# Local attention: order of ScalarE's work in a head pair, and where the softmax reciprocal is spread

### What is the reference?

```python
def _layer(x, wqkv, qs, ksc, wo, lg, lb, w1, b1, w2, b2):
    h = shift_token(x)
    q, k, v = jnp.split(h @ wqkv, 3, axis=-1)      # then to heads
    q = l2norm(q) * qs
    k = l2norm(k) * ksc
    q, k = rotary_xpos(q, k)
    o = local_attention(q, k, v)                   # back from heads
    x = x + o @ wo
    h = shift_token(x)
    ...                                            # layer norm
    a, g = jnp.split(h @ w1 + b1, 2, axis=-1)
    return x + (a * gelu(g)) @ w2 + b2

def local_attention(q, k, v):
    ...
    sim = jnp.einsum('bhwid,bhwjd->bhwij', bq, bk)
    sim = jnp.where(mask, -jnp.finfo(sim.dtype).max, sim)
    attn = jax.nn.softmax(sim, axis=-1)
    out = jnp.einsum('bhwij,bhwjd->bhwid', attn, bv)
```

### Which lines change?

In each group ScalarE now does both exponentials of group g+1 first, then the flipped copy of g, and then all its dense steps; before, the second exponential stood behind the flipped copy and the first dense step. Among the dense steps the feature copy now comes ahead of the norms. The first two value copies move from the ends of dense steps 4 and 8 to the start of groups 1 and 2. On VectorE the reciprocal of the four sums of each row is written to a new tile of four columns, `RS`, and a copy then spreads it to the 256 columns of `RC`; before, the reciprocal itself read the sums spread to 256 columns.

```diff
@@ -211,6 +211,7 @@
         SC = sb("SC", [128, 2, HEADS])
         NB = sb("NB", [128, 2, 2, 2])
         LS = sb("LS", [128, 2, 2, 2])
+        RS = sb("RS", [128, 2, 2, 2])
         RC = sb("RC", [128, 4, 128])
         P = sb("P", [128, 4, 384])
         PT = shared("layers", [128, 2, 512])
@@ -222,6 +223,7 @@
         f_sim = sem("f_sim")
         f_nb = sem("f_nb")
         f_exp = sem("f_exp")
+        f_rs = sem("f_rs")
         f_rc = sem("f_rc")
         f_p = sem("f_p")
         f_ptp = sem("f_ptp")
@@ -1110,23 +1112,23 @@
                     gelus(k)
                 if item(k, h, 1):
                     squares(k, *item(k, h, 1))
+                if item(k, h, 7):
+                    features(k, *item(k, h, 7))
                 if item(k, h, 3):
                     norms(k, *item(k, h, 3))
-                if item(k, h, 7):
-                    features(k, *item(k, h, 7))
-                if k.pre and h in (4, 8, 14, 30):
-                    values(k, (4, 8, 14, 30).index(h))
+                if k.pre and h in (14, 30):
+                    values(k, (14, 30).index(h) + 2)
 
             def act_slot(k):
                 for g in range(8):
+                    if k.pre and g in (1, 2):
+                        values(k, g - 1)
                     if k.heads(g + 1):
                         exponentials(k, *k.heads(g + 1), 0)
+                        exponentials(k, *k.heads(g + 1), 1)
                     if k.heads(g):
                         flipped_act(k, *k.heads(g))
-                    act_dense(k, 4 * g)
-                    if k.heads(g + 1):
-                        exponentials(k, *k.heads(g + 1), 1)
-                    for h in range(4 * g + 1, 4 * g + 4):
+                    for h in range(4 * g, 4 * g + 4):
                         act_dense(k, h)
 
             def layers_act(ph):
@@ -1365,8 +1367,10 @@
 
             def reciprocals(k, m, g):
                 k.wait_ge(f_exp, 16, 2 * g + 2, slot=m)
-                v.reciprocal(RC[:, 2 * (g % 2):2 * (g % 2) + 2, :].rearrange("p t (r d) -> p t r d", r=2),
-                             LS[:, g % 2, :, :].unsqueeze(3).to_broadcast([128, 2, 2, DH])).then_inc(f_rc, 1)
+                v.reciprocal(RS[:, g % 2, :, :], LS[:, g % 2, :, :]).then_inc(f_rs, 1)
+                k.wait_ge(f_rs, 8, g + 1, slot=m)
+                v.tensor_copy(RC[:, 2 * (g % 2):2 * (g % 2) + 2, :].rearrange("p t (r d) -> p t r d", r=2),
+                              RS[:, g % 2, :, :].unsqueeze(3).to_broadcast([128, 2, 2, DH])).then_inc(f_rc, 1)
 
             def flipped_dve(k, m, g):
                 k.wait_ge(f_ptp, 16, 2 * g + 2, slot=m)
```

### What does the profiler show before the change?

The page is one execution under the profiler, slowest core; times in us unless marked ns, Lnnn a source line. Parts: engine busy times, 40 slices in busy tenths (PEclk is TensorE's granted clock), DMA queues, the critical chain, the costliest instruction groups (busy, mean ns, idle before and its releaser), DMA issues. The chain is left out here.

```text
span 3163.5 us, 44621 instructions
## 1 busy us (share of the span) xinstructions
PE 2507.0 (79%) x12492; PEld 1338.3 (42%) x12492; DVE 2454.7 (78%) x5574; ACT 1977.9 (63%) x4833; POOL 1207.6 (38%) x1052
## 2 busy tenths in 40 slices
PE   7999688888888888866767667667888888888887
PEld 3555345445444444422222222223444545444444
DVE  2333388888888888848988989987888888888886
ACT  3444266666656665658777776765666666665664
POOL 1222232233332322228777777763333232223220
PEclk9999799999999999978888898898999999999999
DMA  2000000000000000000000000000000000000000
GB/s 116 1 0 0 1 1 1 1 1 1 1 1 1 1 0 0 1 0 1 1 1 1 0 1 0 0 1 1 1 1 1 0 1 1 1 8 4 4 4 11
DMA packets 1942, 13.50 MB, mean 4 GB/s; under 512 B 192, under 2 KB 192, under 8 KB 1216
## 3 DMA queue, kind: packets, MB, share of 16 engines
q1 hardware_dynamic: 1728, 11.24, 0.9%
HBM read 9.14 MB, written 2.10 MB: 4 GB/s over the span
## 5 line engine op out<-in xcount | busy, mean ns | idle before, releaser
L488 POOL TENSOR_TENSOR arena<-arena 128x512 f32<-128x512 f32 x256 | 325.1, 1270 | 1179.9 <-DVE arena L1439 1179.9
L1368 DVE RECIPROCAL RC<-LS 128x256 f32<-128x256 f32 x256 | 446.9, 1746 | 1.7 <-ACT P L1048 1.5
L514 POOL TENSOR_TENSOR arena<-arena 128x512 f32<-128x512 f32 x256 | 329.0, 1302 | 121.1 <-ACT arena L1208 117.8
L1076 ACT ACTIVATE arena<-psum 128x512 f32<-128x512 f32 x256 | 152.7, 596 | 313.0 <-PE psum L789 312.7
L492 POOL TENSOR_TENSOR arena<-arena,SC 128x512 f32<-128x512 f32 x256 | 267.3, 1044 | 197.6 <-DVE SC L1450 196.9
L1054 ACT ACTIVATE arena<-psum 128x512 f32<-128x512 f32 x256 | 152.6, 596 | 282.4 <-PE psum L699 270.2
L789 PE MATMUL psum<-rest,HA 128*128 128x512 f32 x512 | 277.3, 624 | 55.0 <-DVE arena L1439 55.0
L1525 DVE TENSOR_TENSOR_SCAN arena<-arena,psum 128x512 f32<-128x512 f32 x256 | 310.9, 1214 | 3.2
L740 PE MATMUL psum<-HN,rest 128*128 128x512 f32 (+1 forms) x384 | 217.8, 676 | 113.2 <-ACT arena L1091 79.5
L875 PE MATMUL psum<-BS,tabs 96*128 96x512 bf16 x384 | 143.4, 434 | 202.8 <-DVE arena L1525 201.2
L944 PE MATMUL psum<-arena,first 128*128 128x512 f32 x512 | 284.5, 644 | 11.6 <-POOL arena L505 11.2
(11 more groups left out here) (220 smaller groups left out, 6024.5 us busy)
## 6 DMA issues: line engine op xcount, KB each, us to landing
rest<-in_rest SPq DMA_DIRECT2D x1, 4183.0 KB, 22.5
X<-in_x SPq DMA_DIRECT2D x1, 2048.0 KB, 10.5
out<-X SPq DMA_DIRECT2D x8, 256.0 KB, 2.0
first<-in_first SPq DMA_DIRECT2D x1, 1445.5 KB, 6.1
tabs<-in_tabs SPq DMA_DIRECT2D x1, 1248.0 KB, 13.1
```

The source lines that it names most:

```text
L488: nc.gpsimd.tensor_tensor(CQ[:, part, :], CQ[:, part, :], SQN[:, part, :], ALU.add).then_inc(f_rope, 1)
L514: nc.gpsimd.tensor_tensor(WU[:, k % DEEP, :], RG[:, k % DEEP, :], U[t.j % 2][:, k % 2, :], ALU.mult).then_inc(m_wu, 1)
L1368: v.reciprocal(RC[:, 2 * (g % 2):2 * (g % 2) + 2, :].rearrange("p t (r d) -> p t r d", r=2), LS[:, g % 2, :, :].unsqueeze(3).to_broadcast( ...
```

### How long did it take before?

| what | value |
|---|---|
| three timed runs | 3,165.91, 3,171.33, 3,173.92 us |
| the profiled execution, and its span | 3,165.32 us, 3,163.5 us |
| TensorE matmul, busy | 2,507.0 us, 79% of the span |
| VectorE, busy | 2,454.7 us, 78% |
| ScalarE, busy | 1,977.9 us, 63% |
| GpSimd, busy | 1,207.6 us, 38% |
| mean granted TensorE clock | 0.944 of full speed |

### Faster or slower?

Faster: a run takes 5.1% less time than it did.

The kernel after takes 3,008.09 us, median of four runs (3,005.98 to 3,010.46), against 3,169.84 us before: the ratio is 0.949, with a 95% interval of 0.9473 to 0.9506. That is 162 us less. The profiled execution took 3,008.1 us with a span of 3,006.3 us. The granted TensorE clock is 0.939 of full speed where it was 0.944 in the profiled execution of the kernel before, so the clock gave nothing.

What follows compares the result with a forecast made beforehand. The prediction took TensorE to become the limit of the attention stretches, its 1,579 us at 93% busy giving 1,700 us instead of 1,910 us. With the rest unchanged, 3,171 - 210 = about 2,960 us, range 2,905 to 3,035 us.

Steps and rivals of the forecast that it cites:

- the sum: Whole kernel: 3,171 us less 210 us in the two attention stretches, about 2,960 us; the rest untouched.
- VectorE gains most: Attention stretches: cheaper reciprocal plus copy removes 1.1 us of VectorE's 6.3 us a group, 280 us in all.
- strongest way to slower: Attention groups: freed VectorE time only lengthens its weighted-values wait, late norms cost 0.2 us a group: 3,220 us; slower 0.02.
- TensorE waits for the feature copy, and the second exponential and the norms ahead of it move away: Attention stretches: TensorE's largest idle, 83 us in the first, some 165 us in both; both steps leave the copy's way.
- That wait should mostly go: Attention stretches: most of TensorE's some 165 us wait for the feature copy disappears.
- Its waits for gelus, norms and value copies stay: Attention stretches: these TensorE waits remain once TensorE is the limit; no size given for them.
- TensorE at 93% busy: Attention stretches: 1,579 us floor at 93% busy gives 1,700 us, 210 less; at 90% 155 less, at 96% 265 less.
- Matmul time, forecast to stay: Attention stretches: TensorE's busy time of 1,579 us taken as its floor after the change.
- The rival that late norms start the clip, GpSimd and the transposes later: Attention groups: norms behind the feature copy delay these steps; part of the 0.2 us a group, 3,220 us case; slower 0.02.

### Why the range held and half of the reasoning did not

The main cause of the measured gain of 162 us is the new order of ScalarE's steps, which shortens TensorE's waits for ScalarE's two copies out of the PSUM bank that transposes, value projection and hidden layer share. The feature copy takes out the transposed queries and keys, the value copy the projected values. TensorE's waits for them fell from 168.3 and 43.4 us to 69.4 us and nothing. With the new order alone the kernel took 3,034.3 us against 3,172.4 us for the kernel before on the same chip. With the new reciprocal alone it took 3,168.0 us, a ratio of 0.9986 with an interval of 0.9971 to 1.0002, so no gain that can be told from none.

- **The time.** The forecast was 2,960 us, between 2,905 and 3,035 us; 3,008 us lies inside, 48 us above the middle. The direction was right. That the number came so near is in part luck: two gains that were not in the sum, the wait for the value copies and 28 us less matmul time, made up for much of the idle time that was forecast to go and stayed. With the value copies alone put back the kernel took 3,058.9 us, outside the range.
- **"VectorE gains most" (wrong as a cause).** The price was nearly right: the prediction took 0.65 us for what replaces the 1.75 us reciprocal, and it is 0.17 + 0.29 us; it put VectorE's need at 1,340 us, and it was busy 1,362 us. But nearly all of that engine's freed time was off the path. With the reciprocal alone VectorE was busy 290 us less in the attention stretches, and these were no shorter; its wait for the weighted values went from 178 to 361 us. TensorE lost 12.5 us of idle time, and its matmuls took 12.5 us more at a lower granted clock (0.97 against 0.99 in the first stretch). The prediction had named this as half of its strongest way to slower, that the freed time only lengthens VectorE's wait, and for this part by itself it is what happened. Once the order is changed, the cheap reciprocal is worth 26 us (3,034.3 to 3,008.1), since the wide one then held TensorE for 34.3 us.
- **TensorE waits for the feature copy, and the second exponential and the norms ahead of it move away (right).** The waits fell from 168.3 to 69.4 us. With the second exponential put back into its old place the kernel took 3,052.7 us, and with the norms put back ahead of the copy 3,028.7 us, both against 3,008.1 us; moving the exponential alone on the kernel before gave 3,104.3 us, 69 us less than the kernel before. The exponential did go into the time in which ScalarE waited for the flip, and that wait fell from 270.2 to 46.2 us.
- **"That wait should mostly go" (mis-sized).** Of 168 us in 124 waits, 69 us in 66 waits stayed. Where TensorE's next matmul in its list writes the bank that the copy is still to empty, no order of ScalarE takes the copy's 0.6 us and the hand-overs away. One such wait is 0.78 us with the copy started at once, and the 38 waits of the value projection that stayed are 0.79 us each. The 28 waits of the hidden layer are 1.41 us each. In one of them the transposes ended at 489.23 us, and the copy started only at 490.01 us, behind ScalarE's exponentials and flipped copy. So some 18 us of the 69 us (28 times 0.63 us, an estimate) is not the bare hand-over.
- **"Its waits for gelus, norms and value copies stay" (wrong twice).** The wait for the value copies, 43.4 us, went to zero; with them put back into their old place the kernel took 3,058.9 us, 51 us more. The wait for gelus grew from 27.9 to 41.6 us, because the norms now stand between the feature copy and the gelus; with the norms ahead of the copy again it was 27.0 us. The trace of before had the value copy's wait, and the diff moved the copies, but the prediction did not join the two.
- **TensorE at 93% busy (the term that missed).** No row stood behind the 93%. 1,573.8 us busy in 1,782 us is 88%. The forecast let TensorE's idle time in the stretches fall by 210 us, from 331 to 121 us; it fell by 130 us, from 338 to 208 us. That is 80 us short. Matmul time, forecast to stay, fell by 28 us, and 4 us more went outside the stretches, which leaves the miss of 48 us.
- **The rival that late norms start the clip, GpSimd and the transposes later (did not come).** The transposes' wait for GpSimd is 7.5 us after against 8.2 us before. The late norms do cost something, but at the gelus, 14.6 us of waits. With the norms ahead of the feature copy again the kernel is 20.6 us slower, not faster.

By occupancy alone VectorE was the engine to relieve: it was busy 1,638 of 1,940 us in the attention stretches, 84%, and TensorE's matmuls 83%. The Trainium skill, Perfetto Trace Analysis, section "Identifying the Most-Contended Engine", judges VectorE by its occupancy and says of the engine with the highest one: "Optimize this engine first." Here relieving VectorE alone gave nothing measurable. Its section "Optimization Strategies" says that when the matmul engine is idle waiting for others, those which block the critical path are to be optimized; the runs with the order changed agree, with 138 us.

What stays open: whether another matmul put between the transposes and the next user of their bank would remove the remaining 69 us was not tried, and why the matmul time fell by 28 us is not shown. The parts of the order do not add up. Undone one at a time in the kernel after they cost 20.6 + 44.7 + 50.8 = 116 us; undone together, with the new reciprocal kept, they cost 160 us (3,168.0 against 3,008.1 us). The other 44 us come only when more than one is undone, and which pair they belong to was not tried.

### What carries over to other kernels?

Where in-order engines hand work to and fro and none is full, ask of each idle stretch of the matmul engine which instruction ended it, and then what stood ahead of that instruction in its own engine's list. Work that is ready early belongs into the time in which its engine waits anyway, ahead of the copy that frees a shared bank. Look also at what a step that is moved back now stands ahead of. An engine at 84% can be relieved by 290 us without a measurable gain, so try the cheap part alone before it gets the credit.

### What did the runs show of the hardware?

VectorE's reciprocal costs far more for each column than a copy. 256 columns took 1,746 ns and 4 columns 172 ns, that is (1,746 - 172) / 252 = 6.2 ns a column as an estimate from two sizes, while a copy of 256 columns spread from four took 294 ns, 1.1 ns a column with all its fixed part. The Trainium skill, VectorE: DVE Perf Modes, section "First, the fixed hardware budget", describes the reciprocal as an iterative divide with a repeat count of 8. The trace agrees in so far as the reciprocal costs 5 to 6 times the copy (6.2 against 1.1 ns a column, 1,746 against 294 ns for the whole); no run here shows the count. The copy, which waits for the reciprocal's result through a semaphore on the same engine, starts 0.20 us after the reciprocal's start (407.10 and 407.30 us for the first pair), and the reciprocal takes 0.17 us, so that hand-over cost about 0.03 us.

The time of one and the same kernel and TensorE's granted clock go together; which one moves the other, no run shows. In thirteen runs of the kernel before, the granted clock was 0.936 to 0.943 of full speed, and the time 3,186.1 us at the one end and 3,163.1 us at the other. A difference of 10 us between kernels is to be read beside the clocks of their runs.
